# Shared-lane masks of the preparation: 29 groups by ScalarE and 21 by VectorE, with column and list work moved around them

**Profile.** How to read it: one execution, slowest core, us unless ns; L and a number is a source line. 1 busy time by engine, 2 the same in 40 slices (tenths; PEclk the granted TensorE clock), 3 DMA queues, 4 the chain that set the end, 5 groups by cost and what they waited for, 6 DMA issues and landing times.

```text
span 4908.2 us, 81891 instructions
## 1 busy us (share of the span) xinstructions
PE 4436.2 (90%) x27711; PEld 3815.6 (78%) x27711; DVE 3793.9 (77%) x8168; ACT 3250.2 (66%) x5538; POOL 2249.4 (46%) x2232
## 2 busy tenths in 40 slices
PE   5489999998999998999998999997888886998887
PEld 2148888887888887888887888886777776888886
DVE  8887766667888887888886888887999994555554
ACT  5576676666777775777775777775777784454444
POOL 0237777775555542322222232322333322777776
PEclk9799999999999999999999999999999998999999
DMA  0128888876777766777775777775778874555553
GB/s 24 53 80 300 302 304 308 301 275 222 259 255 258 255 232 214 258 256 255 258 243 200 253 259 255 258 256 194 297 292 303 303 298 138 175 172 171 172 171 124
DMA packets 360067, 1129.16 MB, mean 230 GB/s; under 512 B 65713, under 2 KB 92050, under 8 KB 359394
## 3 DMA queue, kind: packets, MB, share of 16 engines
q1 hardware_dynamic: 257154, 862.14, 49.6%
q0 software_dynamic: 102496, 261.75, 16.4%
HBM read 655.05 MB, written 468.60 MB: 229 GB/s over the span
## 4 chain that ended last, share of the span: by engine, by line
PE 50%; POOL 20%; DVE 11%; issue 10%; ACT 6%; DMA 2%; SPq 0%; DVEq 0%; ACTq 0%; POOLq 0%
PE ps_c L408 9%; PE ps_c L410 9%; PE ps_c L409 9%; POOL out_nodes L743 7%; POOL got L683 6%; PE ps_b L895 6%; PE ps_a L865 6%; PE ps_d L872 6%; POOL rows_p L683 3%; POOL rows_f L683 3%; PE ps_b L872 3%; DMA ein<-in_edge 1%; DVE got L1847 1%; DVE zf_low L1868 1%; ACT res_f L1300 1%
## 5 line engine op out<-in xcount | busy, mean ns | idle before, releaser
L683 POOL DMA_INDIRECT got<-nodes,src_row x1000 | 1041.5, 1041 | 1986.8 <-PE ps_b L895 1424.4
L895 PE MATMUL ps_b<-same,got 128*128 128x128 f32 x4800 | 595.7, 278 | 35.8 <-DMA got<-nodes,src_row 16.5
L895 PEld LDWEIGHTS ps_b<-same,got 128*128 128x128 f32 x4800 | 566.9, 194 | 43.8 <-issue 29.2
L1255 ACT ACTIVATE out_f<-ps_c,bias 128x512 f32<-128x512 f32 x500 | 338.7, 688 | 224.1 <-PE ps_c L410 224.0
L1212 ACT CAST zf_high<-z_f 128x512 fp32r<-128x512 f32 x500 | 296.0, 622 | 241.5 <-DVE z_f L1853 240.9
L408 PE MATMUL ps_c<-zp_high,wc_high 128*128 128x512 f32 x980 | 412.0, 420 | 18.7 <-DVE zp_low L1908 14.9
L408 PE MATMUL ps_c<-zf_high,wc_high 128*128 128x512 f32 x1000 | 416.3, 416 | 6.8 <-DVE zf_low L1868 6.8
L1882 DVE BATCH_NORM_STATS2 stats<-out_f 128x6 f32<-128x504 f32 x400 | 272.8, 684 | 181.5 <-ACT out_f L1255 181.1
L1235 ACT ACTIVATE got<-got 128x1024 f32<-128x1024 f32 x250 | 266.2, 1065 | 202.0 <-DVE got L1847 202.0
L409 PE MATMUL ps_c<-zf_low,wc_high 128*128 128x512 f32 x1000 | 394.5, 395 | 0.0
L410 PE MATMUL ps_c<-zf_high,wc_low 128*128 128x512 f32 x1000 | 394.2, 394 | 0.0
(11 more groups left out here) (358 smaller groups left out, 11574.1 us busy)
## 6 DMA issues: line engine op xcount, KB each, us to landing
nodes<-res_f SPq DMA_DIRECT2D x250, 512.0 KB, 4.0
rows_f<-nodes SPq DMA_DIRECT2D x250, 512.0 KB, 5.5
nodes<-res_p SPq DMA_DIRECT2D x245, 512.0 KB, 2.7
rows_p<-nodes SPq DMA_DIRECT2D x245, 512.0 KB, 6.1
edge_t<-e_out SPq DMA_DIRECT2D x200, 512.0 KB, 3.3
ein<-edge_t SPq DMA_DIRECT2D x200, 512.0 KB
ein<-in_edge SPq DMA_DIRECT2D x50, 512.0 KB
x_slots<-rows_f SPq DMA_DIRECT2D x50, 512.0 KB, 3.2
```

The costliest lines, as they stand in the source:

```text
L683: nc.gpsimd.indirect_dma_start(out=to, out_offset=None, in_=table, in_offset=bass.IndirectOffsetOnAxis(ap=index, axis=0)).then_inc(done, 16)
L895: last = nc.tensor.matmul(ps_b[:, h, c * P:(c + 1) * P], got[:, n % 3, c, h * P:(h + 1) * P], same[:, c, :], start=True, stop=True)
L1255: nc.scalar.activation(out_f[:, ho, :], ps_c[:, ho, :], ACT.Relu, bias=bias[:, ho:ho + 1]).then_inc(f_active, 1)
```

**Timings so far.**

- median of three executions: 4908.73 us (4907.96 to 4911.71)
- profiled execution, its own time: 4909.95 us
- span of the profiled execution: 4908.2 us
- busy, whole span: PE, DVE, ACT, POOL: 90%, 77%, 66%, 46%
- 133.4 to 148.1 us, busy: DVE, ACT: 8.88 us, 0.00 us of 14.70
- 148.1 to 159.4 us, busy: DVE, ACT: 0.00 us, 11.15 us of 11.30
- 159.4 to 170.5 us, busy: DVE, ACT: 9.82 us, 9.03 us of 11.10
- 170.5 to 175.6 us, busy: DVE, ACT: 4.66 us, 0.64 us of 5.10
- 175.6 to 192.6 us, busy: DVE, ACT: 15.76 us, 0.69 us of 17.00
- first gather of messages: starts at 317.31 us

**Computes.**

```python
def _gine_conv(x, e, src, dst, W, b):
    m = jax.nn.relu(x[src] + e)
    aggr = jax.ops.segment_sum(m, dst, num_segments=x.shape[0])
    return jax.nn.relu((x + aggr) @ W + b)
...
    for i in range(L):                     # L = 4
        x = _gine_conv(x, e, src, dst, W_conv[i], b_conv[i])
        e = jax.nn.relu(e @ W_edge[i] + b_edge[i])
        x = _batch_norm(x, gamma[i], beta[i])
    x = _gine_conv(x, e, src, dst, W_conv[L - 1], b_conv[L - 1])
    return x + init
...
x = _layernorm(x + _L0_gnn_ref(x, edge_attr_256, src, dst, ...), axis=-1)
# _L1_gnn_ref: relu(x @ W + segment_sum((x @ M)[src], dst))
x = _layernorm(x + _L1_gnn_ref(x, L1_gnn_W, L1_gnn_M, src, dst), axis=-1)
```

**Modification.** ScalarE makes mask groups 0 to 28 in place of 0 to 35, VectorE 29 to 49 in place of 36 to 49. VectorE works out the columns for the second loop ahead of its mask groups. Directly behind them it reads the result of `taken_nodes` and makes the selector `b`, ahead of `tails_to`; both stood behind the shift of the windows.

```diff
-SAME_ACT, SAME_EVERY = 36, 7
+SAME_ACT, SAME_EVERY = 29, 7
...
             v(last, heads_made)
 
-            for k in range(SAME_ACT, FUSED):
-                dve.wait_ge(same_used, k - 1)
-                dve.wait_ge(same_kept, k - 1)
-                ...
-                last.then_inc(same_hot, 1)
-
-            dve.wait_ge(heads_summed, 1)
-            for h in range(2):
-                v(V.tensor_scalar(tails_to[:, h, :], ps_b[0:CH, 0, 0:2 * P], next_node[:, h:h + 1], None, ALU.is_equal))
-            v(V.tensor_copy(span_nodes, ps_b[:, 0, 2 * P:2 * P + 2]))
 
             high_span_c = rank_n
             ...
             v(V.tensor_scalar(neg_weight, at_lane, -1.0, None, ALU.mult), lanes_known)
 
+            for k in range(SAME_ACT, FUSED):
+                dve.wait_ge(same_used, k - 1)
+                dve.wait_ge(same_kept, k - 1)
+                ...
+                last.then_inc(same_hot, 1)
+
+            dve.wait_ge(same_used, FUSED)
+            pair = ps_d[:, 0, 0:2 * CHUNKS].rearrange("p (c i) -> p c i", i=2)
+            a, b = wide[2][:, 0:CHUNKS], wide[3][:, 0:CHUNKS]
+            v(V.tensor_copy(a, pair[:, :, 1]))
+            v(V.scalar_tensor_tensor(out=a, in0=pair[:, :, 0], scalar=float(TILES), in1=a, op0=ALU.mult, op1=ALU.add))
+            v(V.tensor_tensor(b, taken_upto, taken_before, ALU.subtract))
+            v(V.tensor_scalar(b, b, lane_of, None, ALU.is_gt))
+            dve.wait_ge(heads_summed, 1)
+            for h in range(2):
+                v(V.tensor_scalar(tails_to[:, h, :], ps_b[0:CH, 0, 0:2 * P], next_node[:, h:h + 1], None, ALU.is_equal))
+            v(V.tensor_copy(span_nodes, ps_b[:, 0, 2 * P:2 * P + 2]))
 
             dve.wait_ge(window_got, 16 * 8)
...
             dve.wait_ge(windows_turned, 1)
-            dve.wait_ge(same_used, FUSED)
             nodes_f = wide[1]
             fused_n = nodes_f[:, 0:CHUNKS]
             v(V.tensor_copy(nodes_f, ps_c[:, 0, 0:TILES]))
-            pair = ps_d[:, 0, 0:2 * CHUNKS].rearrange("p (c i) -> p c i", i=2)
-            a, b = wide[2][:, 0:CHUNKS], wide[3][:, 0:CHUNKS]
-            v(V.tensor_copy(a, pair[:, :, 1]))
-            v(V.scalar_tensor_tensor(out=a, in0=pair[:, :, 0], scalar=float(TILES), in1=a, op0=ALU.mult, op1=ALU.add))
             v(V.tensor_tensor(a, a, fused_n, ALU.subtract))
-            v(V.tensor_tensor(b, taken_upto, taken_before, ALU.subtract))
-            v(V.tensor_scalar(b, b, lane_of, None, ALU.is_gt))
             v(V.tensor_tensor(a, a, b, ALU.mult))
```

More of the change, by code:

```diff
@@ L1686, in _ @@
             v(V.tensor_scalar(neg_weight, at_lane, -1.0, None, ALU.mult), lanes_known)
+            for k in range(SAME_ACT, FUSED):
+                dve.wait_ge(same_used, k - 1)
+                dve.wait_ge(same_kept, k - 1)
+                for c in range(QUAD):
+                    i = k * QUAD + c
+                    last = V.tensor_scalar(same_h[:, k % 2, c * P:(c + 1) * P], lane_h, key_c[:, i:i + 1], None,
+                                           ALU.is_equal)
+                last.then_inc(same_hot, 1)
[10 more added lines that the diff above has]
+            v(V.tensor_copy(span_nodes, ps_b[:, 0, 2 * P:2 * P + 2]))
             dve.wait_ge(window_got, 16 * 8)
```

**Effect.** Run time stayed within half a per cent, down by 0.23%.

The changed kernel took 4897.83 us (median of 13 executions, 4891.94 to 4903.61), the kernel before 4910.28 us (13 executions, 4904.49 to 4912.26). The ratio is 0.9977 with a 95% interval of 0.997 to 0.9985: faster, by 11.3 us of 4910 by the ratio and 12.4 us by the medians, with 7 to 15 us inside the interval. In a second comparison the same two gave 4898.54 and 4909.64 us, ratio 0.998 (0.9971 to 0.9989). The profiled execution after the change took 4898.72 us, its span 4897.0 us (before: 4909.95 and 4908.2).

A forecast was written before the change was run, and what follows sets the result against it. The prediction took the preparation's chain through VectorE as the bound: windows 8.2 us earlier plus 1.6 us of list operations gave 9.8 us, so 4908.7 - 9.8 = 4898.9 us. It forecast 4899 us, range 4894.5 to 4903.5 us.

The forecast's parts named there:

- the chain runs through VectorE and shifts everything behind it: In the preparation: the chain runs through VectorE, everything later waits for it and shifts as a whole; the passes are unchanged.
- The column work fills the idle time, to 148.35 us: On VectorE after `heads`: 4.0 us of column work moves from 171.66 into the idle time, 144.35 to about 148.35 us.
- VectorE's 21 groups at 0.75 us each, until 164.1: VectorE's mask groups behind the column work: 21 x 0.75 = 15.7 us, ending at 164.1 us.
- The wait for the last group, the list operations and `tails_to`: Behind VectorE's masks: 0.5 us wait, 1.6 us list operations, 1.2 us `tails_to` with the copy; windows start 8.2 us earlier.
- Another 1.6 us behind the windows: Behind the windows' shift: four list operations of 0.4 us each are gone from there, giving 1.6 us more, 9.8 in all.
- The way to a slower kernel: VectorE's masks beside GpSimd's gathers and ScalarE's copies: pace doubled to 1.5 us, about 4914.6 us; slower kernel's chance 0.03.
- The total: Whole kernel: 4908.7 - 9.8 = 4898.9 us, at the 0.2% bound; chances 0.49 faster by over 0.2%, 0.48 within.

**Why the prediction was right.**

**The main cause of the measured 11 to 12 us** is that VectorE no longer stands idle between `heads` and its mask groups. Before, it finished `heads` at 144.3 us and began its mask groups at 160.03, because ScalarE made groups 30 to 35 alone, mostly 2.3 us apart where VectorE needs 0.75 us, after TensorE had come back at 147.8. After, VectorE fills the wait for TensorE with the column work and makes those groups itself. From `heads` to the first gather of messages this saves 9.25 us. When 9.31 us of VectorE work were put back into the changed kernel, it took 4910.63 us against 4910.14 us of the kernel before: the whole gain was gone. A delay of 37.37 us cost 39.4 us. The 2 to 3 us that the medians moved beyond the preparation's 9.25 us have no shown cause; they are taken up under "What stays open".

**That the chain runs through VectorE and shifts everything behind it.** Right: 9.31 us of VectorE work put back ahead of the shift of the windows brought the first gather of messages back to within 0.2 us of the kernel before, measured from `heads`, and the time with it; 37.37 us of such work made the kernel 39.4 us longer.

**The column work fills the idle time, to 148.35 us.** Right: the masks started at 148.25. With the new order of VectorE's work alone, and ScalarE still making 36 groups, the preparation ended 3.35 us earlier and the kernel took 4905.01 against 4910.14 us.

**VectorE's 21 groups at 0.75 us each, until 164.1.** Right within 0.3 us: they took 16.07 us and ended at 164.32. The excess lies in the first groups, where VectorE once waits 0.20 us for a copy of ScalarE. With the new split alone (29 groups by ScalarE, VectorE's work in its old order) the preparation was 7.3 us shorter in both profiled executions; the split is the larger part.

**The wait for the last group, the list operations and `tails_to`, so that the windows start at 167.4.** Right: 0.36 us of waiting where 0.5 was summed, and the windows started at 167.47.

**Another 1.6 us behind the windows, from the four list operations moved away, 9.8 us in all.** The four operations gave what was summed, but 0.36 us of it was taken back by a longer wait that the sum did not have. From 175.65 us to the write of `node_at` at 198.94 the kernel before needed 23.29 us, the changed kernel from 167.47 to 189.57 us 22.10: 1.2 us less. VectorE waited 1.43 us for TensorE's transposes of the windows, against 1.07 before. Nothing shown accounts for these 0.36 us. The longer wait came in both profiled executions of the changed kernel (1.43 and 1.44 us) and in no other kernel: with either delay put in, or with the new order and the old split, it was 1.08 us, with the new split and the old order 1.07. The sum came to 9.4 us in place of 9.8, and to 9.25 us measured from the end of `heads`, which itself came 0.10 us earlier.

**The way to a slower kernel, a doubled pace of the masks beside GpSimd's gathers.** It did not come: 0.76 us a group over the stretch with the gathers in its first part, 0.75 without any. GpSimd paid instead, and little: two window gathers that ran beside the column operations took 1.19 and 1.20 us in place of 1.01 and 1.00, beside the masks mostly 1.01 to 1.03. The last one ended at 155.7, and the windows started at 167.47, so nobody waited. In the kernel with 9.31 us put back, however, two gathers beside the same column operations took 1.05 and 1.01 us, so no row shows what makes a gather slow. The Trainium skill, page "SBUF — State Buffer", section "Who interferes with whom", states that VectorE and GpSimd share a port pair, that a VectorE operation in a two-port mode and a GpSimd instruction block each other while one holds it, and that a VectorE operation with two SBUF inputs contends with a GpSimd instruction that reads SBUF. The two gathers 0.19 us slower beside the mostly two-input columns agree with it in direction; the 1.05 and 1.01 us beside the same columns do not bear it out.

**The total.** 4899 us was forecast, 4897.83 and 4898.54 us were measured. That the time came so close is in part luck. The preparation gave 0.5 us less than the sum. The medians moved by 12.4 and 11.1 us, about 2 to 3 us more than the preparation's 9.3; the kernel before had itself moved by 1.5 us from the 4908.73 us that the forecast started from. Whether the gain would be more or less than 0.2% was rightly left open: the ratios are 0.9977 and 0.998, and both intervals hold 0.998, the bound itself.

**What stays open.** The medians do not follow the parts' gains in the preparation to the microsecond. The split alone gained 7.3 us there and moved the median by 3.8 and 5.0 us; the order alone gained 3.35 us and moved it by 5.1; the change gained 9.3 and moved it by 12.4 and 11.1. Each gain lies inside its interval, and a single kernel's passes differed by 6.8 us between two profiled executions. But the split alone stood 8.5 and 6.1 us above the change, where its preparation is 2.0 us longer; the same excess twice speaks against scatter alone. Against an effect of the new order as such speaks that with the order in place and 9.31 us put back nothing of the gain was left (4910.63 us against 4910.14). Whether the order of VectorE's work, or only the moment at which the passes begin, bears on them by a few microseconds was not settled.

**What to carry to other kernels.**

When two engines make the items of one queue and the consumer takes them in order, the faster engine's idle time ahead of its share is the place to look: read there who makes the items that it waits for, and at what price each (here 2.3 us apart against 0.75 us). Put work that needs nothing from the queue in front of the wait, and count an idle stretch only once: the two halves gave 7.3 and 3.35 us alone and 9.3 us together. The Trainium skill, page "Perfetto Trace Analysis", section "Optimization Strategy", says to find the gaps of the engine that limits a regime and to follow the semaphore behind each; the gap of 15.72 us on VectorE, an engine busy 77% of the whole span, is such a one.

**What had not been expected of the hardware.**

A delay of 9.31 us moved the median by 12.1 to 12.8 us (4910.63 us against the changed kernel's 4898.54 and 4897.83, which was timed apart from it), and one of 37.37 us by 39.4 us on one chip: 2.8 to 3.5 and 2.0 us more than what was put in. Eleven or more executions of one kernel spread over 8 to 12 us, so this is at the edge of what these runs can tell.
